# A graph attention layer with a mixture-of-experts layer behind it: gathers without fills between them, and another order of gelu, weighing and mixing

## The diff under test

GpSimd's fills, a memset of 400 bytes on each partition after every second gather, go, with their semaphore. ScalarE computes gelu 2 and 3 ahead of its first four weighed slots, gelu 4 and 5 between its parts. VectorE computes the exponents and issues its three weighing operations first and the first mix behind them. The second step of the reciprocal root has one operation fewer, and two operations of the gate become one.

```diff
@@ -99,15 +99,20 @@
     st.wait()
     st.did(nc.vector.tensor_scalar(y.bitcast(I32), h.bitcast(I32), -1.0, 1597463007.0, ALU.mult, ALU.add))
     st.wait()
-    for _ in range(2):
-        st.did(nc.vector.tensor_scalar(h, y, y, v, ALU.mult, ALU.mult))
-        st.wait()
-        st.did(nc.vector.tensor_scalar(t, h, 0.375, -1.25, ALU.mult, ALU.add))
-        st.wait()
-        st.did(nc.vector.tensor_scalar(t, t, h, 1.875, ALU.mult, ALU.add))
-        st.wait()
-        st.did(nc.vector.tensor_scalar(y, y, t, None, ALU.mult))
-        st.wait()
+    st.did(nc.vector.tensor_scalar(h, y, y, v, ALU.mult, ALU.mult))
+    st.wait()
+    st.did(nc.vector.tensor_scalar(t, h, 0.375, -1.25, ALU.mult, ALU.add))
+    st.wait()
+    st.did(nc.vector.tensor_scalar(t, t, h, 1.875, ALU.mult, ALU.add))
+    st.wait()
+    st.did(nc.vector.tensor_scalar(y, y, t, None, ALU.mult))
+    st.wait()
+    st.did(nc.vector.tensor_scalar(h, y, y, v, ALU.mult, ALU.mult))
+    st.wait()
+    st.did(nc.vector.tensor_scalar(t, h, -0.5, 1.5, ALU.mult, ALU.add))
+    st.wait()
+    st.did(nc.vector.tensor_scalar(y, y, t, None, ALU.mult))
+    st.wait()
 
 
 def build(nc, x, src, dst, etype, conv, attn_l, attn_r, h_bias, gate_w, gate_b, W1, b1, W2, b2, out):
@@ -679,11 +684,6 @@
     oid = [sb(f"oid{i}", [P, 1], U32) for i in range(2)]
     typ_cur = [sb(f"typ_cur{i}", [P, CHUNK]) for i in range(2)]
     hot9 = sb("hot9", [P, NS, R1])
-    PAUSE = 400
-    EDGE, RING = 2, 8
-    space_edge = [sb(f"space_edge{i}", [P, EDGE, PAUSE], U8) for i in range(2)]
-    space_ring = sb("space_ring", [P, RING, PAUSE], U8)
-    space_end = [sb(f"space_end{i}", [P, 1], U8) for i in range(2)]
     er_hot = sb("er_hot", [P, NS, H, R1])
     score = sb("score", [P, NS, H])
     ebuf, diff, th, den, rden, ex = (sb(n, [P, H, NS]) for n in ("ebuf", "e_diff", "th", "den", "rden", "ex"))
@@ -747,7 +747,6 @@
     w_in, w_in2, const_in = sem("w_in"), sem("w_in2"), sem("const_in")
     const_ok = sem("const_ok")
     xnw_ok, xtr_ok, xnwT_ok, er_ok, sp_passed = (sem(n) for n in ("xnw_ok", "xtr_ok", "xnwT_ok", "er_ok", "sp_passed"))
-    spaced = sem("spaced")
     idx_staged = sem("idx_staged")
     xidx_staged = sem("xidx_staged")
     row_landed = [[sem(f"row_landed{i}_{k}") for k in range(3)] for i in range(2)]
@@ -929,34 +928,15 @@
                     pool.wait_ge(freed, (w - 2) * PAIRED + (s + 1))
                     alone(pool, pool_passed)
 
-            def spacing(n):
-
-                if n < EDGE or n >= EDGE + 2 * RING:
-                    return space_edge[par][:, n % EDGE, :]
-                return space_ring[:, (n - EDGE) % RING, :]
-
-            def spaced_gather(k):
-
+            def row(k):
                 gather(rows[par], row_landed[par][min(k // SLOTS, 2)], idx_st[par], (k,))
-                if k % 2:
-                    return q.memset(spacing(k // 2), 0)
-
-            def fills(n):
-                pool.wait_ge(spaced, n)
-                alone(pool, pool_passed)
-
-            if not isinstance(w, int) or w >= 2:
-                fills((w - 1) * 3)
+
             for k in range(SURE):
-                if k == 2 * EDGE and (not isinstance(w, int) or w >= 1):
-                    fills(w * 3)
                 if k == 2 * SLOTS and (not isinstance(w, int) or w >= 3):
                     scatter(w - 3, 1 - par)
                 if k % SLOTS == 0:
                     freed_by(k // SLOTS)
-                last = spaced_gather(k)
-                if k in (SURE // 2 - 1, SURE - 1):
-                    last.then_inc(spaced, 1)
+                row(k)
             if isinstance(w, int):
                 pool.wait_ge(cleared, 1)
 
@@ -966,13 +946,10 @@
                     with pool.If(degree > k):
                         if k == 3 * SLOTS:
                             freed_by(3)
-                        if k in (SURE, SURE + SURE // 2 - 2 * EDGE):
-                            fills(w * 3 + (1 if k == SURE else 2))
-                        spaced_gather(k)
+                        row(k)
                         more(k + 1)
 
             more(SURE)
-            q.memset(space_end[par][:], 0).then_inc(spaced, 1)
 
         def window(w, par, half):
 
@@ -1085,12 +1062,13 @@
 
             return v.tensor_tensor(lanes[:, 0:n], rows[par][:, lo:lo + n, 0:AGG], lanes[:, 0:n], ALU.add)
 
-        def weigh_all(w, par, st, between):
+        def weigh_all(w, par, st, first_mix, between):
 
 
             st.did(weighted(par, 0, LANES, lanes))
             st.did(weighted(par, LANES, 12))
             st.did(weighted(par, 12, ACT_LO))
+            first_mix()
             degree = dve.value_load(nb_row[0:1, bass.ds(w * 2 + 1, 1)], min_val=0, max_val=E)
             st.wait()
             alone(dve, dve_passed)
@@ -1217,9 +1195,8 @@
             st.did(v.scalar_tensor_tensor(out=gmask[:], in0=slot_id[:, 0:NE], scalar=ixf[:, 1:2], in1=gmask[:],
                                           op0=ALU.is_equal, op1=ALU.add))
             st.wait()
-            st.did(v.tensor_scalar(gp[:], gp[:], gsum[:, 0:1], None, ALU.mult))
-            st.wait()
-            v.tensor_tensor(cw[:], gp[:], gmask[:], ALU.mult).then_inc(cw_ok, 1)
+            v.scalar_tensor_tensor(out=cw[:], in0=gp[:], scalar=gsum[:, 0:1], in1=gmask[:], op0=ALU.mult, op1=ALU.mult
+                                   ).then_inc(cw_ok, 1)
 
         def mix_start(u, par):
 
@@ -1271,17 +1248,19 @@
             u, upar = w - 1, 1 - par
             ffn = not isinstance(w, int) or w > 0
             kept = {}
-            if ffn:
-                xo_st = mix_start(u, upar)
-                mix(u, upar, 0, xo_st)
             st = exps(w)
+
+            def first_mix():
+                if ffn:
+                    kept["mixing"] = mix_start(u, upar)
+                    mix(u, upar, 0, kept["mixing"])
 
             def second_mix():
                 kept["counts"] = bt.enter(w)
                 if ffn:
-                    mix(u, upar, 1, xo_st)
-
-            weigh_all(w, par, st, second_mix)
+                    mix(u, upar, 1, kept["mixing"])
+
+            weigh_all(w, par, st, first_mix, second_mix)
             nb, g = kept["counts"]
             take(w)
             with dve.If(nb > STATIC):
@@ -1296,9 +1275,9 @@
             bt.leave(w, nb, g)
             post(w, par, half)
             if ffn:
-                mix(u, upar, 2, xo_st)
-                mix(u, upar, 3, xo_st)
-                finish(u, upar, xo_st)
+                mix(u, upar, 2, kept["mixing"])
+                mix(u, upar, 3, kept["mixing"])
+                finish(u, upar, kept["mixing"])
             gate_out_steps(w, gate_in_steps(w))
             next_window(dve, prepare, w, par, half)
 
@@ -1423,14 +1402,14 @@
                 with act.If(w < W - 2):
                     stage(within(w + 2), par)
             if ffn:
+                gelu(u, 2)
+                gelu(u, 3)
                 weigh(w, par, 21, 25)
-                gelu(u, 2)
+                gelu(u, 4)
                 weigh(w, par, 25, 29)
-                gelu(u, 3)
+                gelu(u, 5)
                 weigh(w, par, 29, ACT_HI)
                 next_window(act, node_norm, w, par, half)
-                gelu(u, 4)
-                gelu(u, 5)
                 next_window(act, node_in, w, par, half)
                 gelu(u, 6)
                 gelu(u, 7)
```

## The program it belongs to

```python
# graph part, on xn = layernorm(x)
feat_all = einsum('ni,rhid->rnhd', xn, conv_weights)
feat_src_e = feat_all[edge_type, edge_src]
feat_dst_e = feat_all[edge_type, edge_dst]
el = sum(feat_src_e * attn_l[edge_type], axis=-1)
er = sum(feat_dst_e * attn_r[edge_type], axis=-1)
e = leaky_relu(el + er, 0.2)
alpha = softmax of e over the edges of one destination
x = x + segment_sum(alpha[..., None] * feat_src_e, edge_dst) + h_bias
# expert part, on xf = layernorm(x)
cw = top two of softmax(xf @ gate_w + gate_b), zero elsewhere
for each of 8 experts:
    out += cw[:, e] * (gelu(xf @ W1[e] + b1[e]) @ W2[e] + b2[e])
x = x + out
```

## Where the time went without the edit

| | before |
|---|---|
| median of three runs, us | 1820.12 (1819.29 to 1824.72) |
| the profiled execution, us | 1820.09 |
| its span, us | 1818.0 |
| TensorE busy | 1287.6 us, 71% |
| VectorE busy | 1294.0 us, 71% |
| GpSimd busy | 1335.7 us, 73% |
| ScalarE busy | 780.6 us, 43% |
| share of the last chain: DVE, POOL, PE, ACT | 35%, 14%, 11%, 5% |

### Its profile

One profiled execution on the slowest core, in us unless ns is written; L12 is line 12 of the kernel. 1 busy time (PEld: TensorE's weight loads), 2 busy tenths in 40 slices (PEclk: granted clock), 3 DMA queues, 4 the chain that ended last, 5 costly groups with the idle time before them and its releaser, 6 DMA issues.

```text
span 1818.0 us, 28744 instructions
## 1 busy us (share of the span) xinstructions
PE 1287.6 (71%) x6881; PEld 1041.7 (57%) x6881; DVE 1294.0 (71%) x2578; ACT 780.6 (43%) x2829; POOL 1335.7 (73%) x1704
## 2 busy tenths in 40 slices
PE   6999950007857577777777868686868686868777
PEld 2444420006756567666766767575757575757666
DVE  7760031548887888887878788788888888888782
ACT  3544420205445254544444444454545454544442
POOL 0627568868878788888888888888888888888820
PEclk9999985558869798888888888888989888888888
DMA  8758567323433333333333333333333333333300
GB/s 233 225 162 209 170 197 226 98 75 101 103 85 100 85 99 99 102 99 99 99 100 101 100 99 99 97 102 97 100 99 99 102 99 99 101 100 99 96 28 6
DMA packets 86771, 204.06 MB, mean 112 GB/s; under 512 B 32427, under 2 KB 44645, under 8 KB 82323
## 3 DMA queue, kind: packets, MB, share of 16 engines
q0 software_dynamic: 57504, 147.97, 30.3%
q10 hardware_dynamic: 9596, 33.95, 6.3%
q1 hardware_dynamic: 19485, 20.52, 4.0%
HBM read 162.22 MB, written 40.16 MB: 111 GB/s over the span
## 4 chain that ended last, share of the span: by engine, by line
DVE 35%; POOL 14%; issue 11%; PE 11%; DVEq 9%; ACT 5%; POOLq 1%; DMA 0%; ACTq 0%; SPq 0%
POOL rows L909 10%; DVE fold_ps L1086 10%; DVEq L67 7%; PE y_ps L1513 5%; PE hid_ps L1499 5%; DVE rows L1082 4%; DVE xo L1238 3%; ACT rows L1402 3%; POOL space_ring L942 2%; DVE er_hot L1040 2%; DVE score L1042 2%; ACT hT L1391 1%; DVE hot L1038 1%; POOL xrows L909 1%; DVE xo L1230 1%
## 5 line engine op out<-in xcount | busy, mean ns | idle before, releaser
L909 POOL DMA_INDIRECT rows<-table,idx_st x982 | 944.8, 962 | 247.3 <-issue 236.8
L1513 PE MATMUL y_ps<-w,hT 128*128 128x256 f32 x1920 | 512.1, 423 | 235.1 <-ACT hT L1391 235.1
L1513 PEld LDWEIGHTS y_ps<-w,hT 128*128 128x128 f32 x1920 | 393.7, 212 | 318.2 <-ACT hT L1391 259.7
L1499 PE MATMUL hid_ps<-zT,w 128*128 128x128 f32 x3840 | 490.7, 290 | 0.0
L1499 PEld LDWEIGHTS hid_ps<-zT,w 128*128 128x128 f32 x3840 | 479.5, 206 | 12.8 <-issue 10.0
L1402 ACT ACTIVATE rows<-rows,ex 128x65 f32<-128x65 f32 x1320 | 326.0, 346 | 113.9 <-DVE ex L1073 113.9
L1391 ACT ACTIVATE hT<-hid_ps,b1t 128x128 f32<-128x128 f32 x960 | 271.9, 365 | 203.6 <-PE hid_ps L1499 203.6
L1086 DVE TENSOR_TENSOR fold_ps<-rows,fold_ps 128x780 f32<-128x780 f32 (+1 forms) x348 | 326.9, 939 | 34.1 <-issue 4.7
L600 PE MATMUL feat_ps<-wc,xnT 128*125 128x512 f32 x480 | 219.5, 601 | 1.3 <-ACT xnT L535 1.3
L1082 DVE TENSOR_TENSOR rows<-rows,fold_ps 128x2340 f32<-128x2340 f32 (+1 forms) x76 | 189.8, 2529 | 3.3 <-issue 3.3
L942 POOL MEMSET space_ring<- 128x400 uint8 x414 | 186.8, 451 | 0.1
(11 more groups left out here) (199 smaller groups left out, 1117.4 us busy)
## 6 DMA issues: line engine op xcount, KB each, us to landing
table<-stage ACTq DMA_DIRECT2D x30, 924.0 KB
rows<-table,idx_st POOLq DMA_INDIRECT x982, 2.8
w<-in_L_ffn_W_dram SPq DMA_DIRECT2D x16, 512.0 KB, 13.7
node_row<-ranked SPq DMA_DIRECT2D x30, 132.0 KB
table<-stage ACTq DMA_DIRECT2D x30, 107.2 KB
x_all<-in_x_dram SPq DMA_DIRECT2D x2, 1120.0 KB
wc<-_L_gnn_conv_weights_dram ACTq DMA_DIRECT2D x2, 1024.0 KB, 7.9
attnb<-in_L_gnn_attn_l_dram SPq DMA_DIRECT2D x1, 1024.0 KB, 12.3
```

The costliest lines, as they stand in the source:

```text
L909: q.indirect_dma_start(buf[:, k, :], None, table, bass.IndirectOffsetOnAxis(idx[:, col + k:col + k + 1], 0)).then_inc(landed, 16)
L1499: last = t.matmul(hid_ps[e % 2][:, m * P:m * P + n], w1[:, e, k, m * P:(m + 1) * P], zT[:, k, 0:n], start=(k == 0), stop=(k == KD - 1))
L1513: last = t.matmul(y_ps[p % 2][0:n, (e % 2) * D:(e % 2 + 1) * D], hT[e % 2][:, k, 0:n], w2[:, e, k, :], start=(k == 0), stop=(k == KH - 1))
```

## Expected

VectorE was taken as the limit almost everywhere in the window loop, GpSimd close behind. From 1820 us: 12 off (start), 5 off (late windows), 12 off (ScalarE's order), 12 on (VectorE's order), 18 off (small operations): 1785 us, range 1764 to 1812.

## Timing with the edit

Change in run time: -2.1%.

The changed kernel takes 1781.91 us (median, 1780.67 to 1782.94) against 1820.52 us for the kernel before on the same chip: 38.6 us less, ratio 0.9787, 95% interval 0.9774 to 0.9800. The profiled execution took 1782.94 us, its span is 1781.2 us.

What follows compares the result with a forecast made beforehand.

Steps and rivals of the forecast that it cites:

- the steps on the two orders: ScalarE's new order takes 12 us off late products; VectorE's new order puts 12 us on by waiting for den.
- the fills bring little in the steady loop by themselves: GpSimd's gather pairs take 2.51 instead of 2.82 us; rows arrive nearly in time, so 5 us off for late windows.
- The start: First windows, where 56.6 us of waits for rows lie: some 40 to 60 fills of 0.31 us go, 12 us off.
- The small operations: Reciprocal root and gate on VectorE's path: one operation fewer each in 30 windows, about 0.30 us each, 18 us off.
- VectorE's order: Exponents ahead of the first mix: VectorE waits 0.77 us for ScalarE's den in some 15 windows, 12 us on.
- ScalarE's order: TensorE no longer waits for the third and fourth gelu behind weighing; of VectorE's 14.7 us for late products, 12 off.
- strongest way to the other side: Gathers without gaps slow VectorE's memory accesses or landing rows; 4% of 1294 busy us, 50 us, ending at 1835 us.

## Afterwards

### Why the prediction held, and where it did not

The prediction was 1785 us, with a range of 1764 to 1812; the kernel takes 1781.9. The time was well placed, but the steps on the two orders were not sound, and errors that cancel had a part in it.

The main cause. The change brings 38.6 us because it shortens two paths of nearly equal length at once: GpSimd's, by taking out the fills, and VectorE's, by the rest. The four kernels that show it:

| | fills in | fills out |
|---|---|---|
| all else as before | 1820.8 us | 1806.3 us |
| all else as changed | 1818.0 us | 1781.9 us |

With the fills in, everything else brings 2.8 us; without them, 24.3. The fills alone bring 14.6 us, and on top of the rest 36.1. The medians come from two or three chips, on which the kernel before took 1820.5 to 1821.0 us. The single gains add up to 17.4 us and the whole is 38.9 by this table; the 21.5 us between them belong to neither part alone. With the fills put back GpSimd's last row gather starts at 1733.3 us, against 1735.2 in the kernel before, and VectorE waits 17.1 us for rows behind 1200 us, where it had waited 1.5. In neither of these two does GpSimd wait for VectorE to free rows, so its own work sets its pace: such waits come to 0.6 and 0.8 us between 380 and 1780 us, and to 82.3 us in the changed kernel. The prediction had said that the fills bring little in the steady loop by themselves and keep GpSimd from becoming the limit when VectorE gets faster. That mechanism was right, and so was its size by itself: with the fills taken out of the kernel before alone, the start gave 10.0 us and the 29 windows behind it 4.9 (the prediction: 12 and 5). But its sum has no term for the 21.5 us that neither part brings alone.

Where luck came in. Taken one after another from the kernel before, the fills brought 14.6 us (1820.8 to 1806.3 us; the prediction: 17), then the small operations 13.7 (to 1792.6 us with both old orders; 18), then both new orders together 10.7 (to 1781.9 us; 12 off and 12 on, so nothing). The first two are 6.7 us below the prediction and the orders 10.7 above it, so that the total missed by 3 to 4 us only.

The start, 12 us off for rows that come earlier. Right: VectorE's waits for rows fell from 56.6 to 44.2 us, and the first window's z comes 10.5 us earlier.

The small operations, 18 us off. Right on the changed kernel: put back alone they cost 18.4 us. With both old orders in place they were worth 13.7 us only, and VectorE's waits for products between 410 and 1727 us grew from 18.2 to 25.2 us as they went.

VectorE's order, 12 us on because nothing covers the denominator any more in every second window. Right for this term: 13.1 us in 17 waits of 0.77 us. With VectorE's old order put back alone the kernel took 1774.5 us, 7.4 us less, so the new order does cost on the whole once ScalarE's order is new as well. What the prediction left out is what the order gives: with ScalarE's old order it brought 18.0 us (1792.6 us with both old orders, 1774.6 with VectorE's new one).

ScalarE's order, 12 us off because TensorE need not wait for gelu behind weighing. This is the step that failed. The product waits did go, 13.8 us between 410 and 1727 us in the kernel before:

```profile
DVE xo L1238 <- PE y_ps L1513: 13.8, 16, 1.6
```

But they go without ScalarE's new order as well: with its old order put back alone VectorE waits 2.3 us for products there and the kernel took 1774.6 us, 7.3 us less than with the change. TensorE then waits, between 380 and 1700 us, 185.8 us for gelu instead of 42.9, but 170.2 us for VectorE's z instead of 220.8, and no longer 69.7 us for VectorE's mix. VectorE's order does the same work from the other end; by the program's order the exponents come earlier by a bias addition and a mix (0.42 + 1.00 us), and ScalarE's weighing and gelus with them, which was not tried by itself. With both old orders put back the product waits return, 25.2 us, and the kernel took 1792.6 us. From there ScalarE's order alone brings 18.1 us, more than the 12 forecast, and VectorE's alone 18.0; the second then costs 7. Two remedies for one wait: each suffices, and each has its price.

The price of ScalarE's order is a wait that the prediction did not have: VectorE catches up with ScalarE's weighing, 8.3 us in 9 waits, since gelu now stands ahead of it. A window in which that happens, from the timelines after: the first hidden layers on TensorE, then the wait on VectorE:

```profile
1240.46 6.70 PE L1478 MATMUL hid_ps<-zT,w 128*128 128x128 f32 x32
```

```profile
1269.27 3.12 DVE L1063 TENSOR_TENSOR fold_ps<-rows,fold_ps 128x780 f32<-128x780 f32 x3 [1.33 <-ACT rows L1381]
```

One more effect was not in the sum: with the fills in, VectorE's short operations take longer. The changed kernel with the fills put back keeps VectorE busy 9.7 us longer (1280.4 against 1270.7), and the kernel before 9.2 us longer than without them (1294.0 against 1284.8). The exponents' operation took 9.7 us in 30 instead of 7.8, the copy of types 6.9 in 27 instead of 5.5. The Trainium skill, page "SBUF — State Buffer", section "SBUF: two separate sides", has VectorE and GpSimd share one pair of ports: when a GpSimd operation meets a VectorE operation in a mode that uses two ports, whichever starts first has the pair for its whole instruction. By that a fill can hold up such operations, and the busy times agree; which operation was locked by which was not tried. Nor did a run part how much of the fills' 36.1 us is this and how much is GpSimd's length. GpSimd's length shows as waits for rows: 17.1 us late in the loop and some 11 us more at the start.

Against these gains stand short idle times that are put down to issue: ahead of adding, weighing and the statistics 22.6 us in all, where the changed kernel with VectorE's old order put back has 10.8 us there and 6.3 us ahead of the exponents. They follow VectorE's order of instructions; their cause is open. The tail took back 1.9 us: in the last window the first two hidden layers took 5.80 us instead of 3.67, of which the last section tells.

The prediction's strongest way to the other side, that gathers without gaps slow VectorE (1835 us), did not come true: the mean of 348 additions is 939 ns before and after. The Trainium skill, on the same page and in the same section, has the engines' ports and those of the transfers apart; these means agree.

### What to carry to other kernels

When an engine beside the limiting one hardly ever waits for it, price a change on the pair: put each part back alone and take each out alone, since two paths of equal length make the parts' gains anything but additive. A wait that two reorderings each remove should get one of them, the cheaper by a run; here either one alone beats both by 7 us. A shorter engine program is worth its operations only on the path that ends last: 60 small operations gave 18.4 us here with the fills gone and the orders new, 13.7 us with the old orders, while with the fills in all the other changes together gave 2.8 us.

### What the runs showed of the hardware

TensorE's first hidden layers of a window ran slowly after it had waited for z. In the changed kernel, by columns busy us (count) of PE, PEld, DVE, ACT and POOL, then the granted clock, the DMA share and GB/s:

```profile
1238.00:1245.00 7.00, 6.10 (x27) 5.70 (x28) 5.92 (x26) 1.54 (x6) 5.25 (x6) 0.50 0.36 105
1246.00:1255.00 9.00, 9.00 (x60) 7.95 (x60) 7.52 (x11) 3.18 (x12) 6.67 (x8) 0.97 0.45 127
```

```profile
1238.44 0.69 PE L1451 MATMUL zt_ps<-ident,z 128*128 128x128 f32 x2 [4.57 <-DVE z L1164]
...
1251.28 3.84 PE L1478 MATMUL hid_ps<-zT,w 128*128 128x128 f32 x32
```

Behind 4.57 us of idling the 32 matmuls of the first two hidden layers took 6.70 us, at a granted clock of 0.50 (the 1.2 GHz level), and the next 32 took 3.84 us near full clock. In the loop TensorE has room for this. In the window shown the gelus behind it came late, and with them the weighing that VectorE then waited for, 1.33 us; in the window from 1056.5 us, where the same 32 took 5.26 us at a clock of 0.63 although TensorE had idled for longer, 6.07 us, there was no such wait. That the clock decides it was not tried by itself. In the tail TensorE is the path, and there it cost 2.1 us (5.80 us instead of 3.67 for the 32 matmuls): before, TensorE was at its last products until z came; after, it had been idle for 3.79 us.

Two gathers with nothing between them start 1.25 to 1.26 us apart: 0.95 us of work and 0.30 us until the next. A fill between two makes it 1.56 us, 0.31 us more, although the fill is busy for 0.45.

Where the loop jumps back, in every second window, VectorE is idle for 3.3 to 3.6 us on average, 3.9 us at most, in every kernel measured (43 to 46 us in 13 times), whichever operation stands first behind it. That it is the jump is read from the place; no run took the jump out.
